# Dispatch stage of a Soft-MoE layer: expert products in quarters over four steps with a PSUM bank of their own, and one logit bank for the last two batches

**Trace summary.** One profiled execution on the slowest core, in us unless ns is written; L12 is line 12 of the kernel. 1 busy time (PEld: TensorE's weight loads), 2 busy tenths in 40 slices (PEclk: granted clock), 3 DMA queues, 4 the chain that ended last, 5 costly groups with the idle time before them and its releaser, 6 DMA issues. The chain is left out here.

```text
span 1481.0 us, 30255 instructions
## 1 busy us (share of the span) xinstructions
PE 1362.3 (92%) x9617; PEld 1208.8 (82%) x9618; DVE 888.2 (60%) x1869; ACT 767.5 (52%) x1399; POOL 736.5 (50%) x643
## 2 busy tenths in 40 slices
PE   7996798999999993999979999999999989999998
PEld 3544687888888883777768999899999988999997
DVE  5788422232333334677577777888787863666656
ACT  4554332233333332666466675766766755555553
POOL 6663197755550004230077777776877867440400
PEclk9998798999999997999999999999999999999999
DMA  4102325242200004210042365474474578465350
GB/s 167 58 31 82 126 69 171 96 177 98 89 34 14 14 14 140 61 57 1 1 143 79 92 171 134 128 205 126 136 198 120 150 215 296 154 218 185 144 203 37
DMA packets 112544, 171.50 MB, mean 116 GB/s; under 512 B 6400, under 2 KB 97664, under 8 KB 106336
## 3 DMA queue, kind: packets, MB, share of 16 engines
q1 hardware_dynamic: 103456, 156.27, 33.6%
q0 software_dynamic: 3408, 9.31, 2.1%
q10 hardware_dynamic: 5616, 5.11, 1.0%
HBM read 115.22 MB, written 55.44 MB: 115 GB/s over the span
## 5 line engine op out<-in xcount | busy, mean ns | idle before, releaser
L1903 POOL TENSOR_TENSOR disp_el<-disp_e,disp_eh 128x512 fp32r<-128x512 f32 x128 | 207.5, 1643 | 110.9 <-ACT disp_eh L1782 110.9
L2141 PE MATMUL comb_psO<-hand_parts,comb_eh 128*128 (+1 forms) x1024 | 197.6, 291 | 0.5 <-DVE comb_el L2260 0.5
L1711 PE MATMUL disp_psS<-disp_eh,last_natural 128*128 128x256 f32 x512 | 151.9, 297 | 32.6 <-POOL disp_el L1903 30.4
L2141 PEld LDWEIGHTS comb_psO<-hand_parts,comb_eh 128*128 128x128 f32 x1024 | 156.4, 189 | 0.8 <-DVE comb_el L2260 0.8
L1087 DVE TENSOR_TENSOR moe_hs<-moe_psH,moe_act_a 128x512 f32<-128x512 f32 x78 | 50.2, 685 | 175.7 <-PE moe_psH L981 144.5
L1690 PE MATMUL disp_psL<-disp_ph,hand_xh 128*128 (+1 forms) x512 | 147.6, 288 | 0.0
L1711 PE MATMUL disp_psS<-disp_el,last_natural 128*128 128x256 f32 x512 | 146.0, 285 | 0.0
L1711 PE MATMUL disp_psS<-disp_eh,last_natural_lo 128*128 128x256 f32 x512 | 145.9, 285 | 0.0
L1690 PE MATMUL disp_psL<-disp_pl,hand_xh 128*128 (+1 forms) x512 | 144.7, 283 | 0.0
L1690 PE MATMUL disp_psL<-disp_ph,hand_xl 128*128 (+1 forms) x512 | 144.7, 283 | 0.0
L2141 PE MATMUL comb_psO<-hand_parts,comb_el 128*128 (+1 forms) x512 | 144.0, 281 | 0.0
(11 more groups left out here) (287 smaller groups left out, 3905.3 us busy)
## 6 DMA issues: line engine op xcount, KB each, us to landing
logits<-disp_raw SPq DMA_DIRECT2D x64, 512.0 KB, 4.1
hand_e<-logits SPq DMA_DIRECT2D x32, 1024.0 KB, 6.8
w_raw<-in_w SPq DMA_DIRECT2D x8, 2048.0 KB
disp_wt<-in_w_slot SPq DMA_DIRECT2D x16, 1024.0 KB, 10.2
w_raw<-in_w SPq DMA_DIRECT2D x8, 1024.0 KB
slot_y<-disp_slots SPq DMA_DIRECT2D x64, 128.0 KB, 4.1
disp_bt<-in_b_slot SPq DMA_DIRECT2D x15, 512.0 KB, 6.1
comb_y_in<-slot_y SPq DMA_DIRECT2D x3, 2048.0 KB, 11.6
```

What stands on the lines that cost most here:

```text
L1711: last = nc.tensor.matmul(psS[kd][:, b, :], xp[:, row, cols], ep[:, b, :], start=mc == 0 and b % 2 == 1 and a == 0, stop=mc == MC - 1 and ...
L1903: nc.gpsimd.tensor_tensor(el[mc % 4][:, h * 2:h * 2 + 2, :], e[mc % 4][:, h * 2:h * 2 + 2, :], eh[mc % 4][:, h * 2:h * 2 + 2, :].bitcast(F ...
L2141: last = nc.tensor.matmul(psO[j % 2][:, 0:D], ep[s % EB][:, i, :], yp[:, bass.ds(odd, 1), ch * D:(ch + 1) * D].rearrange("p a d -> p (a d) ...
```

**Timings so far.**

| what | value |
| --- | --- |
| measured, median of 3 runs | 1483.64 us |
| profiled execution | 1482.78 us |
| its span in the trace | 1481.0 us |
| PE busy | 1362.3 us (92%) |
| PEld busy | 1208.8 us (82%) |
| DVE busy | 888.2 us (60%) |
| ACT busy | 767.5 us (52%) |
| POOL busy | 736.5 us (50%) |
| mean granted TensorE clock | 0.973 |

**Computes.**

```python
def _L1_ffn_ref(x, phi, W, b):            # x (4, 1024, 256), phi (256, 64, 32), W (64, 256, 256), b (64, 256)
    logits = jnp.einsum('bmd,dnp->bmnp', x, phi)
    dispatch = jax.nn.softmax(logits, axis=0)                     # over the 4 batches
    bsz, m, n, p = logits.shape
    combine = jax.nn.softmax(logits.reshape(bsz, m, n * p), axis=-1).reshape(bsz, m, n, p)
    slots = jnp.einsum('bmd,bmnp->bnpd', x, dispatch)
    y = jnp.einsum('bnpd,nde->bnpe', slots, W) + b[None, :, None, :]
    out = jnp.einsum('bnpd,bmnp->bmd', y, combine)
    return out
```

**Change tried.** Steps 3, 4, 5 and 6 of a block each make a quarter (2 of the 8 experts) of the products, all in a bank of their own, `psY`. The logits of the first two batches alternate between the banks `psF0` and `psF1`; those of the last two have one bank, `psB`, in every step, which is written again as soon as VectorE has taken the maximum off them in the step before. The slots are laid out so that y of a quarter covers that quarter's slots. The bias comes in quarters in two buffers, two quarters ahead. A half of y is stored once its second quarter is ready, the first half in step 5 and the second in step 7. At the start the logits of step 3 come after piece 15 of the transposes; at the end VectorE makes the low part of the last shares, and the last four quarters use four banks.

```diff
@@ -1556,10 +1556,12 @@
         first_exp = m.sb("first_exp", [P, B, BLK])
         top = [m.sb(f"top{i}", [P, BLK]) for i in range(2)]
         rs = [m.sb(f"rs{i}", [P, BLK]) for i in range(2)]
-        slots = m.sb("slots", [P, 2, KD, NPB // 2, B, PS])
+        slots = m.sb("slots", [P, 2, NPB // 2, KD, B, PS])
         wt = m.sb("wt", [P, KD, NPB, D])
-        bt = m.sb("bt", [P, NPB // 2, D])
-        psL = [m.ps(f"psL{i}", [P, B, BLK]) for i in range(2)]
+        bt = m.sb("bt", [P, 2, NPB // 4, D])
+        psF = [m.ps(f"psF{i}", [P, B // 2, BLK]) for i in range(2)]
+        psB = m.ps("psB", [P, B // 2, BLK])
+        psY = m.ps("psY", [P, NPB // 4, D])
         psS = [m.ps(f"psS{i}", [P, B, BLK]) for i in range(KD)]
         names = ("w_loaded", "b_loaded", "logits", "copied", "top_ready", "less", "peaked", "exp_ready", "pair_sum", "sum_ready",
                  "log_ready", "power_ready", "share_ready", "gone", "y_raw", "y_ready", "stored")
@@ -1575,14 +1577,14 @@
         HALF = NPB // 2
         EVAC = LAG - 1
 
-        y_step = {4: 0, 5: 1}
-        l_bank = (0, 1, 0, 1, 0, 0, 0, 1)
-        Y_BANK = 1
+        QUARTER = NPB // 4
+        y_step = {3: 0, 4: 1, 5: 2, 6: 3}
+        last_y = (psY, psF[0], psF[1], psB)
         EH_LAG = 2
         SPLIT_AT = 4
         PIECES = NT // 2
 
-        SCORE_AFTER = {8: (0,), 11: (1,), 14: (2, 3)}
+        SCORE_AFTER = {8: (0,), 11: (1,), 14: (2,), 15: (3,)}
         SCORED = 4
         EARLY_STEPS = 3
         LATE_HIGHS = 2
@@ -1592,7 +1594,7 @@
 
         def y_place(h):
 
-            return slots[:, h].rearrange("p k n b s -> p (k n b s)").rearrange("p (n e) -> p n e", e=D)
+            return slots[:, h].rearrange("p n k b s -> p n (k b s)")
 
         def rows_of(part, j):
 
@@ -1609,13 +1611,12 @@
                 for kd in range(KD):
                     sp.dma_start(wt[:, kd], w_dram[bass.ds(first, NPB), kd * P:(kd + 1) * P, :].rearrange("n p e -> p n e")).then_inc(w_loaded, 16)
 
-            def load_bias(first, bias=bt):
-                sp.dma_start(bias[:], b_dram[bass.ds(first, HALF), :].partition_broadcast(P)).then_inc(b_loaded, 16)
-
-            def store(k, first, h, next_bias=None):
-                wait(sp, y_ready, k * 2 + (h + 1))
-                if next_bias is not None:
-                    load_bias(next_bias)
+            def load_bias(first, q, before):
+                wait(sp, b_loaded, before * 16)
+                sp.dma_start(bt[:, q % 2], b_dram[bass.ds(first, QUARTER), :].partition_broadcast(P)).then_inc(b_loaded, 16)
+
+            def store(k, first, h):
+                wait(sp, y_ready, k * 4 + 2 * (h + 1))
                 for b in range(B):
                     sp.dma_start(y_dram[b, bass.ds(first, HALF), :, :].rearrange("n s e -> s n e"),
                                  y_place(h)[b * PS:(b + 1) * PS]).then_inc(stored, 16)
@@ -1632,30 +1633,35 @@
 
             load_phi(0, slice(0, 1))
             load(0)
-            load_bias(0)
+            load_bias(0, 0, 0)
             sp.wait_ge(phi_split, 2)
             load_phi(BLK, slice(1, 2))
+            load_bias(QUARTER, 1, 1)
             for mc in range(MC):
                 keep(0, mc, 0)
             with sp.Fori(1, NBLK) as k:
                 here, cols = sp.snap(k * NPB), sp.snap(k * BLK)
                 last = [sp.snap((k - 1) * NPB + h * HALF) for h in range(2)]
+                bias = [sp.snap((k - 1) * NPB + (q + 2) * QUARTER) for q in range(4)]
                 after, other = sp.snap((k + 1) % NBLK * BLK), sp.snap((k + 1) % 2)
                 wait(sp, phi_split, 2 * k + 2)
                 load_phi(after, bass.ds(other, 1))
                 for mc in range(MC):
                     keep(k, mc, cols)
                     if mc - 1 in y_step:
-                        h = y_step[mc - 1]
-                        store(k - 1, last[h], h, last[1] if h == 0 else here)
+                        q = y_step[mc - 1]
+                        wait(sp, y_ready, (k - 1) * 4 + (q + 1))
+                        load_bias(bias[q], q, (k - 1) * 4 + (q + 2))
+                        if q % 2 == 1:
+                            store(k - 1, last[q // 2], q // 2)
                 load(here)
             for q in range(4):
                 sp.wait_ge(kept[q], NBLK * (MC // 4) * 16)
             hand.load_logits(sp, 0)
             sp.wait_ge(peaked, NBLK * MC)
-            sp.wait_ge(b_loaded, (2 * NBLK - 1) * 16)
+            sp.wait_ge(b_loaded, (4 * NBLK - 2) * 16)
             sp.wait_ge(sum_ready, NBLK * MC)
-            load_bias((NBLK - 1) * NPB + HALF, late_bias)
+            sp.dma_start(late_bias[:], b_dram[(NBLK - 1) * NPB + HALF:NBLK * NPB, :].partition_broadcast(P)).then_inc(b_loaded, 16)
             sp.wait_ge(stored, (NBLK - 1) * 2 * 16 * B)
             hand.load_first_y(sp, 0, hand.EARLY)
             hand.load_logits(sp, 1)
@@ -1679,15 +1685,15 @@
                     wait(pe, lo, 2 * mc + 2)
                 if mc == 0:
                     wait(pe, phi_split, 2 * k + 2)
-                wait(pe, less, 2 * (g - 1 if mc < 5 else g if mc < 7 else g - 3))
-                if mc == 7:
-                    wait(pe, y_ready, k * 2)
-                p = l_bank[mc]
+                wait(pe, less, 2 * (g - 1))
                 for b in range(B):
+                    if b == B // 2:
+                        wait(pe, less, 2 * g - 1)
+                    out = psF[mc % 2] if b < B // 2 else psB
                     t = b * TB + mc
                     for kd in range(KD):
                         for a, (xp, pp) in enumerate(((xh, ph), (xh, pl), (xl, ph))):
-                            last = nc.tensor.matmul(psL[p][:, b, :], xp[:, kd, t * P:(t + 1) * P],
+                            last = nc.tensor.matmul(out[:, b % 2, :], xp[:, kd, t * P:(t + 1) * P],
                                                     pp[:, half, kd, :].rearrange("p a n -> p (a n)"),
                                                     start=b % 2 == 0 and kd == 0 and a == 0, stop=kd == KD - 1 and a == 2,
                                                     skip_group_check=True)
@@ -1715,17 +1721,17 @@
                         last.then_inc(half_summed, 1)
                 last.then_inc(gone, 1)
 
-            def expert(k, h, bank, reads, copies=1):
+            def expert(k, q, out, copies=1):
                 wait(pe, w_loaded, k * (16 * KD) + 16 * KD)
                 wait(pe, slots_ready[0], k + 1)
                 wait(pe, slots_ready[1], k + copies)
-                wait(pe, less, reads)
-                if h == 1 and bank == Y_BANK:
-                    wait(pe, y_ready, k * 2 + 1)
-                for i in range(HALF):
+                if out is psY:
+                    wait(pe, y_ready, k * 4 + q)
+                h, first = divmod(q * QUARTER, HALF)
+                for i in range(QUARTER):
                     for kd in range(KD):
-                        last = nc.tensor.matmul(psL[bank][:, i, :], slots[:, h, kd, i, :, :].rearrange("p b s -> p (b s)"),
-                                                wt[:, kd, h * HALF + i, :], start=kd == 0 and i % 2 == 0, stop=kd == KD - 1,
+                        last = nc.tensor.matmul(out[:, i, :], slots[:, h, first + i, kd, :, :].rearrange("p b s -> p (b s)"),
+                                                wt[:, kd, q * QUARTER + i, :], start=kd == 0 and i == 0, stop=kd == KD - 1,
                                                 skip_group_check=True)
                 last.then_inc(y_raw, 1)
 
@@ -1737,7 +1743,7 @@
                 if mc < LAG and not fresh:
                     contract(k - 1, mc - LAG + MC, draining and mc == LAG - 1)
                 if mc in y_step and not draining and not fresh:
-                    expert(k - 1, y_step[mc], Y_BANK, k * (2 * MC) + 8)
+                    expert(k - 1, y_step[mc], psY)
 
             for g in range(PIECES):
                 turn(g)
@@ -1751,9 +1757,9 @@
                     step(k, mc, bass.ds(odd, 1))
             for mc in range(LAG):
                 step(NBLK, mc, None, draining=True)
-            for h in range(2):
-                expert(NBLK - 1, h, Y_BANK - h, 2 * NBLK * MC, copies=2)
-            wait(pe, y_ready, NBLK * 2)
+            for q in range(4):
+                expert(NBLK - 1, q, last_y[q], copies=2)
+            wait(pe, y_ready, NBLK * 4)
             keep_turning(nc, c, psS[0][:, 0, 0:P], 32)
 
         @block.scalar
@@ -1782,12 +1788,11 @@
                     nc.scalar.activation(eh[mc % 4][:, h * 2:h * 2 + 2, :], e[mc % 4][:, h * 2:h * 2 + 2, :], ACT.Copy).then_inc(eh_ready, 1)
 
             def copy_half(g, mc, half):
-                nc.scalar.activation(raw[mc % 4][:, half * 2:half * 2 + 2, :], psL[l_bank[mc]][:, half * 2:half * 2 + 2, :],
-                                     ACT.Copy).then_inc(copied, 1)
+                nc.scalar.activation(raw[mc % 4][:, half * 2:half * 2 + 2, :], (psB if half else psF[mc % 2])[:], ACT.Copy).then_inc(copied, 1)
 
```

(44 more changed lines are left out.)

**Estimate beforehand.** PE sets the dispatch's pace, but not alone: it waits for POOL's low parts, POOL for ACT and DVE. Gains of 12 us against losses of 11 to 18 us: likeliest 2 us more, 1486 us; range 1473 to 1500 us.

**Outcome.** Change in run time: +0.62%.

The changed kernel takes 1494.56 us, the median of 8 runs (1488.87 to 1495.45), against 1483.87 us before (8 runs): a ratio of 1.0062, 95% interval 1.0044 to 1.0079. In a later comparison it was 1493.59 us against 1485.81 us, 1.0053 (1.0036 to 1.007). It is a little slower, by 0.5 to 0.6% or 8 to 11 us.

A forecast was written before the change was run, and what follows sets the result against it.

The forecast's parts named there:

- no change worth the name: Whole kernel: likeliest 2 us more, 1486 us; chances 0.25 faster by over 0.5%, 0.40 within 0.5%, 0.35 slower by over 0.5%.
- 12 us of gains: Dispatch: about 5 us from the bias, about 4 us from step 4 waits, 3 us from start and end.
- 11 to 18 us of losses: Block borders: waits for y's stores cost PE 14 to 21 us over seven blocks, less 3 us already paid.
- The bias: Dispatch, step 7: DVE's 15.3 us of waits for the bias go, saving PE about 5 us.
- The quarters, the start and the end: PE's 0.70 us wait in step 4 goes in most blocks, about 4 us; start and end may bring 3 us.
- The late stores: Borders of all seven blocks: stores land about 926 us in the block shown; ACT waits 3 to 5 us, PE pays 2 to 3.
- strongest way to a loss: All seven borders: stores land near 8.3 us, ACT stands 7 us, PE pays 5 us each, 35 us; time 1504 us.
- The price of a wait: Block border: an ACT wait of 3.24 us cost PE 0.64 + 1.24 us a step later.
- The single bank: After a border: the last bank also holds the next logits; counted with the wait's price, 2 to 3 us per block.

**Why the prediction was right within its range, and where it was wrong.**

The prediction forecast 1486 us, 2 us more than before and between 1473 and 1500 us, and called it no change worth the name. The change made the kernel slower, by a ratio of 1.0062: 1494.56 us against 1483.87 us. The range held it; the centre was 8.6 us too low, and a small loss is what came instead of no change. It forecast 12 us of gains and 11 to 18 us of losses; the dispatch shows 13.3 and 21 us. Another 4.2 us of the difference between the two traces lie ahead of the dispatch, where the forecast has no term.

**The main cause of the measured outcome** is that the second half of y is now stored one step later, behind the logits of step 7, while ScalarE still waits for the stores at the end of that step. It stands 4.1 to 7.7 us at each of the seven borders between blocks, and VectorE, GpSimd and TensorE stand behind it. With only that wait moved to the copy that needs it, two steps on, the changed kernel took 1469.17 us where the kernel before took 1480.47 us; with only the stores put ahead of the logits of step 7 it took 1470.13 us. In the traces the dispatch takes 491.65 us in the kernel before and 499.33 us in the changed one; with the wait moved it takes 487.99 and 474.66 us. So the wait costs the changed kernel 499.33 - 474.66 = 24.7 us and cost the kernel before 3.7 us, 21 us more, and the rest of the change gives back 487.99 - 474.66 = 13.3 us. That splits the 7.7 us between the two traces; it is no second measurement of them. By the ratios of the whole kernels, 0.9972 and 0.9916 with the wait moved, the rest of the change gives back less, 0.56% or about 8 us, with some 5 us of uncertainty (an estimate from their intervals). The part ahead of the dispatch, told of at the end, differs between these executions as well.

**The bias.** The prediction said that VectorE's 15.3 us of waits for it cost TensorE about 5 us. With the second load of each block and the wait for it left out, the kernel before with its wait moved fell from 1482.5 to 1477.61 us, 3.0 us of it seen in the dispatch. About right, if somewhat high.

**The quarters, the start and the end.** Beside the bias the prediction put 7 us on them: 4 us for TensorE's 0.70 us waits in step 4 of most blocks, 3 us for the start and the end of the stage. The runs leave 13.3 - 3.0 = 10.3 us for all of it, and its place is not where the prediction had it. A block takes 56.1 to 56.2 us in the kernel before with its wait moved and one load of the bias, and 54.6 us in the changed kernel with its wait moved, in sum 9.4 us over six blocks; the two ends bring about 1 us. So the gain inside a block was about twice what was counted, and the ends a third. All gains together, 12 us, came near the 13.3 us because the misses cancel, which is luck. Which part of the change inside a block, the quarters or the new order of banks, brings the 1.5 us was not told apart.

**The late stores.** This is the term that was mis-sized. The prediction saw the wait, at the right place and in all seven blocks, gave it 3 to 5 us and charged TensorE 2 to 3 us for each, 14 to 21 us, or 11 to 18 us more than before. Measured were 24.7 us, or 21 us more. Five of the seven stands were as forecast: 4.1 to 4.8 us, and the four blocks among them whose period can be read take 57.5 to 57.7 us against 54.6 us without a stand, 2.9 to 3.1 us more. The other two, 7.46 and 7.68 us, are what the sum left out: these blocks take 60.3 and 60.5 us, 5.7 and 5.9 us more. The step that failed is the landing of the stores. The prediction took it as the median of all stores, 4.1 us after issue, for every border. ScalarE was released 2.8 to 3.5 us after the last issue at five borders, but 6.2 us at one long border (1046.01 against 1037.63 + 2.23) and 6.4 us at the other. The prediction had named this as its strongest way to a loss, with ScalarE standing 7 us and TensorE paying 5 us, but for all seven blocks; it came in two.

The price of a wait was read rightly. In the kernel before, the block in which ScalarE stands 3.24 us takes 58.0 us, and 56.2 us is the period with the wait moved: 1.9 us, the 0.64 + 1.24 us that the prediction had read off TensorE. In both kernels a block grows by the stand, less what ScalarE waits there for the logits anyway (1.07 us before, 1.47 us in the changed kernel), less about 0.3 us.

**The single bank.** The prediction named it as an addition to that price, and the expectation written before the experiment held that it takes this bank to hand ScalarE's delay to TensorE. That fell. In the changed kernel TensorE does wait for the bank, 18.7 us in eight waits, but with the late stores alone, and two pairs of banks as before, the kernel took 1490.93 us against 1480.47 us, as much as the whole change costs. The delay then arrives through the low parts, for which TensorE waits 35.6 us instead of 30.4 us. That a block pays for a stand by the same rule with and without the single bank speaks against a dearer wait through it; no run changes the bank alone.

**The clock.** Behind the two long stands, after TensorE had waited 4.19 and 4.39 us for the bank, its granted clock was 0.57 from 1049 to 1053 us and 0.51 from 1107 to 1114 us, that is mostly 1.2 GHz and not 2.4; the prediction had no such term. These two blocks are longer by the same rule as those at full clock, so no cost of the low clock beyond the stand shows in them. TensorE's wait of 1.24 us for the low parts, which stands in the short blocks, is missing there.

**What stays open.** Why the transfers were slow at two borders (145 and 154 GB/s behind the issue of the stores, where the other five had 252 to 275 GB/s) no run tells; a second trace of the changed kernel has it at the same two. And 4.2 us of the difference between the two traces lie ahead of the dispatch, in unchanged code. The dispatch starts at 743.29 us before and at 747.51 us after. Other traces lie anywhere between or near these, whatever the kernel: 742.19 us in the kernel before with its stores late, 747.18 us in the kernel before with its wait moved, 745.10 us in the changed kernel with its wait moved and 747.17 us in it with its stores first. So it varies by itself; whether the changed kernel starts late more often, and so owes it some of its measured loss, was not tested.

**What to carry to other kernels.**

When work is spread over more steps, look at what is sent out after its last part, and at who waits for that: the issue moves with the last part, and a wait that was nearly free at its old distance (3.7 us in all) becomes the pace of every iteration (24.7 us). Put such a wait right ahead of the instruction that overwrites the buffer, not at the end of the step before, and issue the transfer that is awaited first ahead of larger ones that nobody awaits. Here a wait of an engine that was busy for only half of the time was paid almost in full: all but what the engine waits at that place anyway, and 0.3 us. Read the price of a wait from the period of the iterations with and without it, and take the landing of a transfer from its worst place in the trace as well as from its median.

**What the runs showed of the hardware.**

VectorE's subtraction of the log of the sums (128x1024, both inputs in SBUF) has two durations. The line's instructions, kernel after and, in the second fence, before: min, median and max in ns.

```profile
L1975 DVE TENSOR_TENSOR disp_e<-disp_e,disp_rs x64: 1215/2150/2244, 766.1 to 1223.6; 128x1024 f32<-128x1024 f32 x64
```

```profile
L1963 DVE TENSOR_TENSOR disp_e<-disp_e,disp_rs x64: 1207/1226/2223, 761.9 to 1211.8; 128x1024 f32<-128x1024 f32 x64
```

It takes 1.2 us where it starts 0.35 us or more ahead of GpSimd's low parts, and 2.2 us where it starts just behind them, as here by 0.17 us (kernel after):

```profile
1037.15 3.54 POOL L1908 TENSOR_TENSOR disp_el<-disp_e,disp_eh 128x512 fp32r<-128x512 f32 x2 [1.82 <-ACT disp_eh L1788]
1037.32 2.22 DVE L1975 TENSOR_TENSOR disp_e<-disp_e,disp_rs 128x1024 f32<-128x1024 f32 x1
```

GpSimd's pair takes 3.54 us there. Where VectorE starts first it takes 3.72 us if VectorE is 0.35 us ahead, 3.07 us if 0.57 us and 2.98 us if 1.1 us. After the change 36 of VectorE's 64 subtractions take over 2 us, before it 25, and the mean is 1774 ns against 1605 ns; nothing above rests on it. The Trainium skill, page "SBUF — State Buffer", section "SBUF: two separate sides", says that VectorE with two SBUF inputs and a reading GpSimd share a pair of ports as an exclusive lock, and that the later one blocks until the first is done. The trace agrees that the two disturb each other, but not with a full block: half of GpSimd's pair, 1.77 us, less the 0.17 us and with VectorE's own 1.22 us would be 2.8 us (an estimate), and 2.22 us were measured.

Unexpected as well was how far a landing can lie behind its issue in a busy moment: the stores of y, 128 KB each, land 2.1 us after issue at best in the changed kernel and 6.0 us at worst, and ScalarE's standing at the border goes with it, 4.65 us at 252 GB/s and 7.46 us at 145 GB/s within one execution.
